# Graph 0's attention scores taken four heads at a time from Q and K in place, with a new order of the work

## The edit

All 48 units of graph 0 are made from the split halves of Q and K where they lie in SBUF, without the spill to DRAM and back. Four heads of one node tile are made together: twelve matmuls on 32 rows each, head g on quarter g of PE's rows and into its own bank of four, ordered by half product and then by head. A group starts when the four units before are masked. The side ring of that stage has two banks for four; banks 4 and 5 join it after graph 0's units. The constants and two of the four tiles of x are loaded from ACT's queue. All masks are made by POOL (one before), and three more high halves of weights by DVE. The table of slots is new throughout; its first lines are shown.

```diff
-SCORE_BANKS, TURN_BANKS, SIDE_BANKS = (0, 1), (2, 3), (4, 5, 6, 7)
+SCORE_BANKS, TURN_BANKS, SIDE_BANKS = (0, 1), (2, 3), (6, 7)
+LATE_BANKS = (4, 5)
+WIDE_BANKS = SCORE_BANKS + LATE_BANKS
 AHEAD = 2
 EXP_AHEAD = 0
-DIRECT = 8
...
-put("co", 0, -21.9)
-put("la", 0, -39.3, -34.7, -34.7, -28.6, 44.9, 47, 51.3, 54.9, 69, 71.6, 72.8, 74.3, 89.7, 91.2, 91.2, 95.1)
-put("lb", 0, -31.3, -30.9, -23.9, -23.9, 46.5, 49.5, 51.6, 56.3, 72, 72.8, 72.8, 77.2, 90.7, 91.7, 96.4, 98.2)
-put("h1", 0, -18.9, -18.9, -17.7, -16)
-put("wm", 0, -21.8, -19.7)
-put("wm", 0, 0.9, 9.7, 18.4, 21.8, 32.6, 32.8, first=3)
-put("wr", 0, -7.9, -4.3)
-put("qk", 0, -13.6, -13.6, -3.9, -0.5, 8.3, 10.6)
...
+put("co", 0, -19.7)
+put("la", 0, -167.6, -142.1, -134.1, -89.1, 46.4, 47.7, 53.2, 55.4, 68.9, 71.8, 73.2, 74.8, 91.1, 91.5, 98, 98)
+put("lb", 0, -101.9, -91.4, -69.1, -56.9, 49, 53.5, 56.3, 56.3, 70.7, 72.8, 75.3, 75.6, 91.9, 91.9, 100.5, 106.5)
+put("h1", 0, -75.3, -34.8, -34.8, -24.8)
+put("wm", 0, -59.7, -26.1)
+put("wm", 0, 9.3, 12.3, 19, 26.2, 33.4, 37, first=3)
+put("wr", 0, -9.3, -8.4)
+put("qk", 0, -20.1, -16.3, 4.4, 5.8, 8.3, 12.3)
+put("wv", 0, -52.6)
+put("mk", 0, -35.1, -30, -4.3, 8.1)
+put("v", 0, -8.4, -7.3, 0.9, 0.9)
...
-VECTOR_TAKES = [{1, 9, 17, 20, 21, 29, 31, 33, 37, 40, 41}, {17, 28, 35, 47}]
...
+VECTOR_TAKES = [{1, 9, 13, 15, 17, 20, 22, 25, 28, 32, 35, 39, 41}, {10, 20, 28, 31, 39}]
+
+
+
+ACT_DIVIDES = {(1, 0), (1, 1), (1, 2), (1, 3), (1, 4), (1, 5), (1, 6)}
+
+POOL_BLOCKS = {(0, 3), (0, 6), (0, 7), (1, 2), (1, 3), (1, 4), (1, 6)}
+
+POOL_MASKS = {(0, 0), (0, 1), (0, 2), (0, 3), (1, 0), (1, 1), (1, 2), (1, 3)}
+
+POOL_SUMS = {(0, 0), (0, 1), (0, 2), (1, 0)}
+
+VECTOR_HIGH = {(0, 0), (0, 2), (0, 3), (0, 4), (0, 5)}
...
-    tail = False
+    tail = late = False
     for w in order:
+        if not late and SLOTS[w] >= UNITS + 1:
+
+            late, r = True, 0
+            ring = [*LATE_BANKS, *sorted(SIDE_BANKS, key=lambda x: SLOTS[last[x]])]
+            last |= {b: "wide" for b in LATE_BANKS}
         if not tail and SLOTS[w] >= B * UNITS + 1:
 
             tail, r = True, 0
-            ring = sorted(SIDE_BANKS, key=lambda x: SLOTS[last[x]]) + [*SCORE_BANKS, *TURN_BANKS]
+            ring = sorted(SIDE_BANKS + LATE_BANKS, key=lambda x: SLOTS[last[x]]) + [*SCORE_BANKS, *TURN_BANKS]
             last |= {b: "scores" for b in SCORE_BANKS} | {b: "turned" for b in TURN_BANKS}
         bank = ring[r % len(ring)]
         table[w] = (bank, last[bank])
...
-        def split_of(k):
+        def split_of(b, k):
 
             w, m = k % 2, k // 2
-            return wt[:, w, 0:2, :] if m % 2 else qk_split[:, w, :, :]
-
-        def split_free(b, k):
-
-            w, m = k % 2, k // 2
-            return (b, w, m - 2) if m >= 2 else (b - 1, w, 2 if m == 0 else 1) if b else None
+            if m == 0 or (b, m) == (1, 2):
+                return qk_split[:, w, :, :]
+            return wt[:, w, 0:2, :] if m == 1 else wt[:, w, 2:4, :]
...
                 bank, before = BANKS[kind, b, k]
-                if before == "scores":
+                if before == "wide":
+                    pe.wait_ge(masked, UNITS)
+                elif before == "scores":
                     pe.wait_ge(masked, B * UNITS)
                 elif before == "turned":
...
+            def group_scores(n):
+
+                m, t = n // (G * T), n // G % T
+                if t == 0:
+                    pe.wait_ge(emptied["qk"], 2 * m + 2)
+                if n:
+                    pe.wait_ge(masked, n)
+                for a, bb in SPLITS:
+                    for g in range(G):
+                        rows_g = slice(HD * g, HD * g + HD)
+                        last = nc.tensor.matmul(ps[:, WIDE_BANKS[g], :], split_of(0, 2 * m)[rows_g, a, nodes(t)],
+                                                split_of(0, 2 * m + 1)[rows_g, bb, :], start=(a == bb), stop=(a == 1),
+                                                tile_position=(HD * g, 0))
+                        if a == 1:
+                            last.then_inc(scored, 1)
+
+            def scores(n):
                 m, t, g = n // (G * T), n // G % T, n % G
-                direct = i == 0 and n < DIRECT
-                if direct:
-                    pe.wait_ge(emptied["qk"], 2)
-                elif n % (G * T) == 0 or i == 0 and n == DIRECT:
+                if n % (G * T) == 0:
                     for w in range(2):
-                        wait_packed(pe, i, w, m)
-                if UNITS * i + n >= len(SCORE_BANKS):
-                    pe.wait_ge(masked, UNITS * i + n - len(SCORE_BANKS) + 1)
-                dst = ps[:, SCORE_BANKS[n % len(SCORE_BANKS)], :]
-                if direct:
-
-                    rows_g = slice(HD * g, HD * g + HD)
-                    for a, bb in SPLITS:
-                        last = nc.tensor.matmul(dst, split_of(0)[rows_g, a, nodes(t)], split_of(1)[rows_g, bb, :],
-                                                start=(a == bb), stop=(a == 1), tile_position=(HD * g, 0))
-                    last.then_inc(scored, 1)
-                else:
-                    h = G * m + g
-                    nc.tensor.matmul(dst, q_pack[:, h, nodes(t)], k_pack[:, h, :], start=True,
-                                     stop=True).then_inc(scored, 1)
+                        wait_packed(pe, 1, w, m)
+                pe.wait_ge(masked, UNITS + n - len(SCORE_BANKS) + 1)
+                h = G * m + g
+                nc.tensor.matmul(ps[:, SCORE_BANKS[n % len(SCORE_BANKS)], :], q_pack[:, h, nodes(t)], k_pack[:, h, :],
+                                 start=True, stop=True).then_inc(scored, 1)
 
             def turn_probs(i, n):
...
-                if 0 <= n + AHEAD < B * UNITS:
-                    scores(*divmod(n + AHEAD, UNITS))
+                if 0 <= n + AHEAD < UNITS and (n + AHEAD) % G == 0:
+                    group_scores(n + AHEAD)
+                elif UNITS <= n + AHEAD < B * UNITS:
+                    scores(n + AHEAD - UNITS)
                 for s in ORDER["pe"].get((n, False), ()):
...
-                    if b == 0 and m == 2:
-
-                        act.wait_ge(scored, DIRECT)
-                    if split_free(b, k) and (DIRECT < G * T or split_free(b, k)[0::2] != (0, 0)):
-                        wait_spilled(act, *split_free(b, k))
-                    nc.scalar.activation(split_of(k)[:, 0, :], bank_of(kind, b, k), ACT.Identity,
+                    if b and m < 2:
+
+                        act.wait_ge(scored, G * T * (m + 1))
+                    elif b:
+                        wait_spilled(act, b, w, 0)
+                    nc.scalar.activation(split_of(b, k)[:, 0, :], bank_of(kind, b, k), ACT.Identity,
                                          bias=col16[:, w, m:m + 1]).then_inc(qk_hi, 1)
...
+            for t in range(1, T, 2):
+                nc.scalar.dma_start(x_res[:, 0, t, :], by_tile(x, 0)[:, t, :]).then_inc(x_loaded[t], 16)
+            nc.scalar.dma_start(col_t[:, :, :], cols).then_inc(const_dma, 16)
+            nc.scalar.dma_start(beta_t[:, 0:1], beta).then_inc(const_dma, 16)
...
-                nc.vector.tensor_tensor_reduce(sp[:, r, :], ps[:, SCORE_BANKS[n % len(SCORE_BANKS)], :], maskb[:, t, :],
+                bank = SCORE_BANKS[n % len(SCORE_BANKS)] if i else WIDE_BANKS[n % G]
+                nc.vector.tensor_tensor_reduce(sp[:, r, :], ps[:, bank, :], maskb[:, t, :],
                                                -SCORE_SCALE, BIG, ALU.add, ALU.min,
...
-            nc.gpsimd.dma_start(col_t[:, :, :], cols).then_inc(const_dma, 16)
-            nc.gpsimd.dma_start(beta_t[:, 0:1], beta).then_inc(const_dma, 16)
...
-                sp_q.dma_start(heads[b, k], split_of(k)).then_inc(spilled[b][w][m], 16)
-                if b:
-
-                    sp_q.wait_ge(scored, UNITS * (b - 1) + G * T * (m + 1))
-
+                sp_q.dma_start(heads[b, k], split_of(b, k)).then_inc(spilled[b][w][m], 16)
                 sp_q.wait_ge(spilled[b][w][m], 16)
...
-            for t in range(T):
+            for t in range(0, T, 2):
...
-            for w in range(2):
-                if DIRECT < G * T:
-                    pack(0, w)
-            pack(0, 2)
-            pack(0, 3)
-            pack(0, 4)
-            pack(0, 5)
             pack(1, 0)
```

More of the change, by code:

```diff
@@ L98, in put @@
         SLOTS[kind, b, first + k] = slot
-put("co", 0, -21.9)
-put("la", 0, -39.3, -34.7, -34.7, -28.6, 44.9, 47, 51.3, 54.9, 69, 71.6, 72.8, 74.3, 89.7, 91.2, 91.2, 95.1)
-put("lb", 0, -31.3, -30.9, -23.9, -23.9, 46.5, 49.5, 51.6, 56.3, 72, 72.8, 72.8, 77.2, 90.7, 91.7, 96.4, 98.2)
-put("h1", 0, -18.9, -18.9, -17.7, -16)
-put("wm", 0, -21.8, -19.7)
-put("wm", 0, 0.9, 9.7, 18.4, 21.8, 32.6, 32.8, first=3)
-put("wr", 0, -7.9, -4.3)
-put("qk", 0, -13.6, -13.6, -3.9, -0.5, 8.3, 10.6)
-put("wv", 0, -13.4)
@@ new lines @@
+put("h1", 0, -75.3, -34.8, -34.8, -24.8)
[6 more added lines that the diff above has]
+put("v", 0, -8.4, -7.3, 0.9, 0.9)
```

(36 more changed lines are left out.)

## The program it belongs to

```python
h = jnp.maximum(_layernorm(x), 0.0)
q, k, v = (split_heads(h @ W + b) for W, b in ((Wq, bq), (Wk, bk), (Wv, bv)))
scores = jnp.einsum('bhqd,bhkd->bhqk', q, k) / sqrt(32) + beta * adj
scores = jnp.where(adj > 0, scores, -9e15)
x = x + merge_heads(softmax(scores) @ v)
h = jnp.maximum(_layernorm(x), 0.0)
for layer in range(2):
    a = softmax(h @ h.T / sqrt(384)) * adj
    attn = a / (a.sum(-1) + 1e-10)
    ctx = triu(attn, 1) @ (h @ Wl.T + bl) + diag(attn) * (h @ Ws.T + bs) + tril(attn, -1) @ (h @ Wr.T + br)
    h = relu(layernorm(ctx) * ln_w + ln_b)
x = x + h
```

## Baseline

| | before |
|---|---|
| time, median of 3 (lowest to highest) | 330.21 us (329.55 to 331.49) |
| profiled execution, its own time | 329.92 us |
| its span, slowest core (all cores) | 327.7 us (322.2 to 327.7) |
| granted TensorE clock, all cores | 0.969 to 0.979 |
| PE, weight load, DVE busy | 299.7, 193.6, 255.9 us |
| ACT, POOL busy | 182.6, 121.3 us |
| DMA | 23.13 MB, mean 71 GB/s |
| chain that ended last, by engine | PE 59%, DVE 21%, DMA 7%, issue 5% |

### One profiled run, no edit

One profiled execution on the slowest core, in us unless ns is written; L12 is line 12 of the kernel. 1 busy time (PEld: TensorE's weight loads), 2 busy tenths in 40 slices (PEclk: granted clock), 3 DMA queues, 4 the chain that ended last, 5 costly groups with the idle time before them and its releaser, 6 DMA issues.

```text
span 327.7 us, 7083 instructions; the slowest of 8 cores (322.2 to 327.7 us)
## 1 busy us (share of the span) xinstructions
PE 299.7 (91%) x2486; PEld 193.6 (59%) x2486; DVE 255.9 (78%) x701; ACT 182.6 (56%) x434; POOL 121.3 (37%) x175
## 2 busy tenths in 40 slices
PE   5799999999787999999999999999999979999790
PEld 2553476566454676676666767666765646666450
DVE  3559669977496987479988876999997699858686
ACT  1335579999795958265855744774823261215510
POOL 6520707183631712031412041134465045431643
PEclk9899579999999999999999999999999999999797
DMA  7995565437655230000000000031110000000001
GB/s 152 293 323 198 142 187 162 120 81 151 153 123 189 79 118 4 0 3 0 3 0 2 2 0 3 1 74 56 51 50 0 2 0 0 3 0 2 1 24 72
DMA packets 14626, 23.13 MB, mean 71 GB/s; under 512 B 1408, under 2 KB 10112, under 8 KB 14464
## 3 DMA queue, kind: packets, MB, share of 16 engines
q1 hardware_dynamic: 13664, 19.14, 20.4%
q0 software_dynamic: 928, 3.54, 4.3%
HBM read 17.96 MB, written 4.72 MB: 69 GB/s over the span
## 4 chain that ended last, share of the span: by engine, by line
PE 59%; DVE 21%; DMA 7%; issue 5%; POOL 3%; ACT 3%; DVEq 0%; ACTq 0%; POOLq 0%
PE ps L429 23%; PE ps L435 13%; PE ps L512 7%; PE ps L485 6%; PE ps L472 5%; PE ps L537 4%; DVE sp L683 4%; DMA maskb<-in_adj 3%; DMA u_sb<-in_weights 2%; DMA beta_t<-in_beta 2%; DVE u_sb L819 2%; DVE xn L741 2%; DVE wt L850 2%; DVE xn L745 2%; PE ps L532 1%
## 5 line engine op out<-in xcount | busy, mean ns | idle before, releaser
L683 DVE CUSTOM_DVE_ANT_0 sp<-ps,maskb 128x512 f32<-128x512 f32 x96 | 64.9, 685 | 16.1 <-PE ps L537 12.5
L429 PE MATMUL ps<-w,ht 128*128 128x384 f16 x432 | 75.8, 326 | 0.5 <-DVE u_sb L808 0.3
L576 ACT ACTIVATE sp<-sp,neg_max 128x512 f32<-128x512 f32 x96 | 69.3, 723 | 8.3 <-DVE neg_max L683 8.1
L586 ACT ACTIVATE pt<-ps 128x512 f32<-128x512 f32 x81 | 48.4, 598 | 28.4 <-PE ps L435 25.4
L435 PE MATMUL ps<-ident,sp 128*128 128x128 f32 x384 | 60.8, 282 | 2.0 <-ACT pt L586 0.9
L429 PEld LDWEIGHTS ps<-w,ht 128*128 128x128 f16 x432 | 41.6, 98 | 27.0 <-issue 0.6
L435 PEld LDWEIGHTS ps<-ident,sp 128*128 128x128 f32 x384 | 46.1, 144 | 16.8 <-issue 9.0
L951 POOL TENSOR_TENSOR h<-hf,h 128x384 f16<-128x384 f32 x32 | 30.1, 949 | 47.4 <-ACT h L645 47.4
L537 PE MATMUL ps<-k_pack,q_pack 96*128 96x512 f16 x88 | 34.2, 388 | 2.6 <-DVE neg_max L683 2.6
L964 POOL TENSOR_TENSOR x_res<-x_res,o_n 128x128 f32<-128x128 f32 x24 | 11.6, 488 | 59.1 <-DVE o_n L801 59.1
L645 ACT ACTIVATE h<-hf 128x384 f16<-128x384 f32 x32 | 16.2, 520 | 23.1 <-DVE hf L844 23.1
(11 more groups left out here) (95 smaller groups left out, 473.5 us busy)
## 6 DMA issues: line engine op xcount, KB each, us to landing
q_pack<-heads SPq DMA_DIRECT2D x18, 128.0 KB, 2.9
k_pack<-heads SPq DMA_DIRECT2D x18, 128.0 KB, 2.8
maskb<-in_adj SPq DMA_DIRECT2D x8, 256.0 KB, 9.1
heads<-qk_split SPq DMA_DIRECT2D x8, 256.0 KB, 2.8
adj_mix<-in_adj SPq DMA_DIRECT2D x2, 1024.0 KB, 7.3
row_t<-in_rows SPq DMA_DIRECT2D x1, 1920.0 KB, 17.7
adj_mix<-in_weights POOLq DMA_DIRECT2D x3, 576.0 KB, 10.0
u_sb<-in_weights POOLq DMA_DIRECT2D x3, 576.0 KB, 7.1
```

Source lines behind the costliest of these rows:

```text
L429: last = nc.tensor.matmul(dst, left(c, a), right(c, b), start=(n == 0), stop=(n == len(terms) - 1))
L576: nc.scalar.activation(sp[:, r, :], sp[:, r, :], ACT.Exp, bias=neg_max[:, n:n + 1], scale=-1.0, accum_out=z_att[:, n:n + 1]).then_inc(expe ...
L586: nc.scalar.activation(pt[:, n % PT_RING, :], ps[:, TURN_BANKS[n % 2], :], ACT.Copy).then_inc(pt_ready[0], 1)
L683: nc.vector.tensor_tensor_reduce(sp[:, r, :], ps[:, SCORE_BANKS[n % len(SCORE_BANKS)], :], maskb[:, t, :], -SCORE_SCALE, BIG, ALU.add, ALU ...
```

## Measured

The kernel now needs 5.3% less time.

The changed kernel takes 311.58 us (median of 4 runs, 311.49 to 312.56), against 329.88 us for the kernel before in the same comparison. The ratio is 0.9469 (95% interval 0.9427 to 0.951): 18.3 us less, where 5.1 us less was forecast.

The account below looks back on a forecast made before the run. The prediction took graph 0's score stage as bound by PE, with DVE and ACT close behind. It summed -4.9 - 2.5 - 1.5 + 3.8 = -5.1 us to 325 us, range 316 to 335.

Parts of the forecast that it names:

- Quarters overlap, a group costs about 0.85 us, and forty packed units cost the same.: Graph 0's scores: four heads on separate row quarters take about 0.85 us, against 0.88 us for four packed units; no gain.
- The eight units that were direct one by one save 4.9 us.: Graph 0's eight direct score units: 0.82 us each falls to 0.21, saving about 4.9 us at full clock.
- Nothing for the clock.: Stage from 36 to 38 us, where direct units ran at a granted clock of 0.50: no gain counted for clock.
- The start comes 2.5 us earlier, by other queues and by moved work.: Kernel start: constants on another queue, two V tiles and one projection moved behind the first scores; 2.5 us saved.
- The freed transfers are worth 1.5 us of the 3 us that PE idles at 86 to 94 us.: Graph 0's six spills and eighteen reads dropped: 1.5 us of PE's idle time at 86 to 94 us saved.
- Group hand-overs and two side banks fewer cost 3.8 us.: Graph 0's scores: eleven waits for masking cost 3.3 us, two side banks for four perhaps 0.5 us more.
- The strongest counter-case of the prediction: Graph 0's twelve groups: hand-overs empty DVE and ACT, 1 us each, about 335 us; slower by over 0.5% given 0.22.

## Looking back

### Why the prediction was wrong

The prediction said 325 us (316 to 335) from 330.2; the kernel took 311.6 us, 18.3 us less in place of 5.1. The direction was right, the size was missed by more than threefold.

The main cause of the outcome: four heads' scores are made at once on four quarters of PE's rows, straight from Q and K where they lie, in an order of work laid out for it. Neither half does it alone. The new order with the old way of making scores took 325.96 us; the new scores with the old order took 333.73 us, slower than before; both together took 311.58 us. Along the first path the 18.3 us divide into 3.9 for the order, 7.7 for the scores made in place (318.22 us with graph 0's spills and reads still run), and 6.6 for doing without those transfers.

- **"Quarters overlap, a group costs about 0.85 us, and forty packed units cost the same."** Right. Twelve matmuls took 0.83 us, and units 16 to 32 of graph 0 took 23.7 us before and 23.2 us after. With all twelve matmuls on one quarter they took 2.76 us and the kernel 338.7 us, 27 us more. The Trainium skill, page TensorE: Matmul & The Clock Gate, Part 3, section Measured speedup vs the span model, gives 3.07 times for four row tiles of this shape. Here 2.76 to 0.83 is 3.3 times, a little more, and the measurement decides.
- **"The eight units that were direct one by one save 4.9 us."** The mechanism was right, its worth was mis-sized. The sum charged all eight with 0.82 us each, but the first two already overlapped (six matmuls in 0.83 us), so at full clock it should have said 7 x 0.82 - 2 x 0.83 = 4.1 us. On the slowest cores PE's time for these eight units fell from 7.2 to 2.3 us, part of both at half clock. Between unit 0 and unit 8, where other work was moved too, the kernel gained 2.2 us. Under the new order, making the scores in place was worth 7.7 us with the transfers kept, and 6.8 us of it were there by unit 8. The sum took matmul time alone. It left out that four score banks let PE run ahead: with two, PE idled 6.18 us for DVE, with V's matmuls stuck behind. What the shorter matmuls bring without the banks was not tried.
- **"Nothing for the clock."** Missed. In the kernel before all eight cores ran at half clock for 3 to 10 us between 32 and 45 us, where the direct units ran one by one or had just run; in the changed kernel three cores fell back at 27 us, for 3.4 us, and none after that until the tail, and the median of the means rose from 0.974 to 0.988. The clock missing over the span, counted in us of full clock, fell from 8.5 to 3.8 us (324.5 x 0.0263 and 307.6 x 0.0124). The clock's own share of the end was not isolated.
- **"The start comes 2.5 us earlier, by other queues and by moved work."** The first unit came 3.4 us earlier. The queues were not what did it: with the first loads as before the kernel took 312.3 us, no difference that can be told. PE began the first scores 5.9 us earlier by the median (20.3 us for 26.2), but 2.5 of these were lost again, because the new order has DVE do a layer norm of graph 1 ahead of its first unit, and DVE waited up to 4.5 us for graph 1's x.
- **"The freed transfers are worth 1.5 us of the 3 us that PE idles at 86 to 94 us."** Mis-sized: 6.6 us. The estimate looked at one gap of PE. With the transfers run again, 2.6 us were lost by unit 16 already, where ACT waited 2.6 us in place of 0.6 for a weight that landed later. DVE then waited 3.0 us in place of 1.4 for graph 1's first mask, which was asked for 4.1 us later.
- **"Group hand-overs and two side banks fewer cost 3.8 us."** Under the new order PE waited 1.0 us and DVE 2.3 us at the hand-overs, no more than the 3.3 us put down for them; what the two side banks cost was not measured. Under the old order the same waits were 11.3 and 8.5 us. The strongest counter-case of the prediction, about 335 us by engines emptied at each group, is what the new scores did with the old order (333.7 us).
- **The step that failed** is above all one that the sum did not have: the new order table and sets were read as a by-product of the new scores and given no term. Under the new scores they are worth 22.1 us (333.7 to 311.6). After graph 1's first unit, where the scores are made as before, the new table needs 214.8 us with either way of making graph 0's scores, the old one 221.2 and 224.0 us. So 6.4 us of the gain lie in a part of the kernel that the forecast never looked at. Putting four of the sets back cost 9.6 us, 4.2 of them there. Beside it the freed transfers were sized at 1.5 us and measured 6.6.

### What to carry to other kernels

When a diff moves a schedule as well as a computation, give the schedule its own term and look at the whole span, not at the stage that the title names. For each piece that an in-order engine does ahead of the critical one, look up what that piece waits for: here a layer norm of the other graph held the first unit although its scores and its mask were ready. A chain of waits names only one releaser at each step, so check it against the engine's own timeline and another core. Products with 32 rows that are made one by one are worth pairing up in fours on the row quarters, provided that four result banks can be had and the order of the other work fills the time of each hand-over. Transfers that nobody waits for directly still cost: here they made the weights and masks land later, on which ACT and DVE did wait.

### What the runs showed of the hardware

The clock fell with PE fully busy. With every score matmul of graph 0 on one quarter of the rows, the slowest core was granted 1.00 from 34 to 44 us, 0.83 from 44 to 54 us and 0.84 from 74 to 84 us, while PE was busy 10.00 of 10 us in each. In that kernel's stage of graph 0's scores the clock fell to 1.2 GHz for 3.4 us at a time, three to six times a core. With the twelve matmuls of a group spread over four quarters, the changed kernel was granted 1.00 from 40 to 50 us with PE busy 10.00 of 10 us:

```profile
40.00:50.00 10.00, 10.00 (x131) 6.45 (x130) 9.68 (x27) 9.38 (x25) 6.46 (x8) 1.00 0.00 1
```

The Trainium skill, page TensorE: Matmul & The Clock Gate, section What's actually happening, has the clock set by how busy PE has been recently; busy time as the profile counts it does not tell these two kernels apart. What in the work on one quarter makes the clock fall was not tried by itself.

POOL takes 3.9 us for a mask in three instructions (1.93, 0.69 and 1.27 us) and DVE 1.17 us in two (0.42 and 0.75 us). Whether moving all eight to POOL pays by itself no run shows. The first mask was ready before DVE came to its first unit, but ahead of graph 1's first unit DVE waited 1.0 to 2.6 us for POOL's mask on six of the eight cores of the changed kernel.
